# A graph network of four layers: layer 1's normalisation and means moved from VectorE to ScalarE, block ends without GpSimd's drain

## The edit

Every block ends without a drain of GpSimd, and the number of groups whose rows are gathered in the dense part goes from 37 to 36. In layer 1, ScalarE takes each tile's row sum (a copy with an accumulated output), scales it, takes the squares about it with accumulation, and the root. VectorE makes the reciprocal and the offset. ScalarE then writes both copies of a tile's normalised rows at once, with Relu, scale and bias. The means are four scaled copies by ScalarE from PSUM to PSUM, in place of one VectorE product. ScalarE's rounds are written out instead of looped. `inverse` and the sums move to SBUF with two buffers.

```diff
@@ -51,7 +51,7 @@
-EARLY = 37
+EARLY = 36
 LATE_TILES = (EG - EARLY) * TG
...
-        with nc.Block() as block:
+        with nc.Block(no_gpsimd_drain=True) as block:
...
@@ -1260,12 +1260,13 @@
         LEAD = 6
         wrel = sb("l1_wrel", [P, PAIRS, D])
         types = sb("l1_types", [P, 2, WIDE, GS])
-        cen = sb("l1_cen", [P, TG, D])
         h1 = sb("l1_h1", [P, 2, TG, 2, D])
-        squares = sb("l1_squares", [P, TG, D])
-        stats = k.bank[7][:, 0:TG]
-        roots = sb("l1_roots", [P, TG])
-        inverse = k.bank[7][:, TG:2 * TG]
+        unused = sb("l1_unused", [P, 2, D])
+        shift = sb("l1_shift", [P, 2, TG])
+        sums = sb("l1_sums", [P, 2, TG])
+        roots = sb("l1_roots", [P, 2, TG])
+        inverse = sb("l1_inverse", [P, 2, TG])
+        offset = sb("l1_offset", [P, 2, TG])
         z = sb("l1_z", [P, 2, WIDE, GS])
         agg = sb("l1_agg", [P, 2, GS])
         part = k.bank[6][:, 0:TG * D].rearrange("p (t d) -> p t d", d=D)
@@ -1273,15 +1274,17 @@
         wrel_in, types_in = sem("l1_wrel_in"), k.pair_of_sems("l1_types_in", ctx)
         types_shifted = sem("l1_types_shifted")
         gathered, scattered = k.pair_of_sems("l1_gathered", ctx), sem("l1_scattered")
-        ln, sq_done, rooted, inverted = sem("l1_ln"), sem("l1_sq_done"), sem("l1_rooted"), sem("l1_inverted")
-        turned, doubled = sem("l1_turned"), sem("l1_doubled")
+        summed, shifted, squared, rooted, inverted = (
+            sem("l1_" + n) for n in ("summed", "shifted", "squared", "rooted", "inverted"))
+        turned, doubled, eps_made = sem("l1_turned"), sem("l1_doubled"), sem("l1_eps_made")
+        eps = sb("l1_eps", [P, 1])
         z_made, z_used = sem("l1_z_made"), sem("l1_z_used")
-        scanned, rows_done, updated = sem("l1_scanned"), sem("l1_rows"), sem("l1_updated")
+        scanned, rows_done, updated, part_made = sem("l1_scanned"), sem("l1_rows"), sem("l1_updated"), sem("l1_part_made")
 
         def xs(g):
             return k.x_src[:, bass.ds(g.n * TG, TG), :]
 
-        with nc.Block() as block:
+        with nc.Block(no_gpsimd_drain=True) as block:
             @block.sync
             def _(sp):
                 sp.dma_start(wrel[:, :, :], k.rel_rows[:, :].rearrange("(k r) (i o) -> (r i) k o", r=2, o=D)).then_inc(wrel_in, 16)
@@ -1302,13 +1305,15 @@
                         gather_group(pool, g, ((k.x_src, k.x1_table, k.src_idx),), gathered, k.pool_wait)
                     g = r - LEAD
                     if g.within(EG):
-                        scatter_slots(pool, g, k, updated, g.n * 2 + 2, k.x2_table, scattered)
+                        scatter_slots(pool, g, k, updated, g.n + 1, k.x2_table, scattered)
 
                 unrolled(EG, LEAD, step)
                 pool.wait_ge(scattered, EG * TG * 16)
 
             @block.vector
             def _(vec):
+                vec.memset(eps[:, :], LN_EPS).then_inc(eps_made, 1)
+
                 def mask(g, n):
 
                     if not g.within(EG):
@@ -1327,20 +1332,14 @@
 
                     now, done = r.within(EG), (r - 3).within(EG)
                     g = r
-                    n = g.n * 4
-                    if now:
-                        vec.wait_ge(gathered[g.buf], (g.half + 1) * (TG * 16))
-                        vec.tensor_reduce(stats[:, :], xs(g), AX.X, ALU.add).then_inc(ln, 1)
                     mask(r - 1, 0)
-                    if now:
-                        vec.wait_ge(ln, n + 1)
-                        vec.scalar_tensor_tensor(out=cen[:, :, :], in0=xs(r), scalar=float(D),
-                                                 in1=stats[:, :].unsqueeze(2).to_broadcast([P, TG, D]),
-                                                 op0=ALU.mult, op1=ALU.subtract).then_inc(ln, 1)
                     mask(r - 1, 1)
                     if now:
-                        vec.wait_ge(sq_done, g.n + 1)
-                        vec.tensor_reduce(roots[:, :], squares[:, :, :], AX.X, ALU.add).then_inc(ln, 1)
+                        vec.wait_ge(rooted, g.n + 1)
+                        vec.reciprocal(inverse[:, g.buf, :], roots[:, g.buf, :]).then_inc(inverted, 1)
+                        vec.wait_ge(inverted, g.n * 2 + 1)
+                        vec.scalar_tensor_tensor(out=offset[:, g.buf, :], in0=shift[:, g.buf, :], scalar=0.125, in1=inverse[:, g.buf, :],
+                                                 op0=ALU.mult, op1=ALU.mult).then_inc(inverted, 1)
                     g = r - 2
                     if g.within(EG):
                         vec.wait_ge(z_used, (g.n + 1) * PAIRS)
@@ -1351,54 +1350,66 @@
                         vec.tensor_tensor_scan(agg[:, g.buf, :], k.same[:, bass.ds(g.n * GS, GS)], k.bank[3 + g.buf][:, :],
                                                agg[:, (g - 1).buf, GS - 1:GS] if g.from_first() else 0.0,
                                                ALU.mult, ALU.add).then_inc(scanned, 1)
+                    mask(r - 1, 2)
                     g = r - 3
-                    m = g.n * 2
                     if done:
-                        vec.wait_ge(rows_done, g.n + 1)
-                        if g.from_first():
-                            vec.wait_ge(updated, m)
-                        vec.tensor_tensor(part[:, :, :], k.bank[2][:, 0:TG * D].rearrange("p (t d) -> p t d", d=D),
-                                          k.inv_deg1[:, bass.ds(g.n * TG, TG)].unsqueeze(2).to_broadcast([P, TG, D]),
-                                          ALU.mult).then_inc(updated, 1)
-                    mask(r - 1, 2)
-                    if now:
-                        vec.wait_ge(rooted, r.n + 1)
-                        vec.reciprocal(inverse[:, :], roots[:, :]).then_inc(inverted, 1)
-                    if done:
-                        vec.wait_ge(updated, m + 1)
+                        vec.wait_ge(part_made, (g.n + 1) * TG)
                         own = k.x_dst[:, bass.ds(g.n * TG, TG), :]
                         vec.tensor_tensor(own, part[:, :, :], own, ALU.add).then_inc(updated, 1)
-                    if now:
-                        vec.wait_ge(inverted, r.n + 1)
-                        if r.from_second():
-                            vec.wait_ge(turned, (r - 2).n + 1)
-                        scale_rows(vec, ln, cen[:, :, :], inverse[:, :], h1[:, r.buf, :, 0, :])
                     mask(r - 1, 3)
 
                 rounds(vec, EG, 3, step)
 
             @block.scalar
             def _(act):
-                def step(r):
+                act.wait_ge(eps_made, 1)
+
+                def step(r):
+                    g = r - 3
+                    if g.within(EG):
+                        act.wait_ge(rows_done, g.n + 1)
+                        if g.from_first():
+                            act.wait_ge(updated, g.n)
+                        for t in range(TG):
+                            at = g.n * TG + t
+                            act.activation(part[:, t, :], k.bank[2][:, t * D:(t + 1) * D], ACT.Copy,
+                                           scale=k.inv_deg1[:, at:at + 1]).then_inc(part_made, 1)
                     g = r
-                    if g.within(EG):
-                        act.wait_ge(types_in[g.buf], (g.half + 1) * 16)
-                        if g.from_second():
-                            act.wait_ge(z_made, (g - 1).n * MASKS)
-                        for n in range(1, WIDE):
-                            act.activation(types[:, g.buf, n, :], types[:, g.buf, 0, :], ACT.Copy,
-                                           bias=float(-2 * n)).then_inc(types_shifted, 1)
-                    if g.within(EG):
-                        act.wait_ge(ln, g.n * 4 + 2)
-                        act.activation(squares[:, :, :], cen[:, :, :], ACT.Square, scale=0.125).then_inc(sq_done, 1)
-                    g = r
-                    if g.within(EG):
-                        act.wait_ge(ln, g.n * 4 + 3)
-                        act.activation(roots[:, :], roots[:, :], ACT.Sqrt, bias=k.eps_col[:, 0:1]).then_inc(rooted, 1)
-                        act.wait_ge(ln, g.n * 4 + 4)
-                        act.activation(h1[:, g.buf, :, 1, :], h1[:, g.buf, :, 0, :], ACT.Copy).then_inc(doubled, 1)
-
-                rounds(act, EG, 0, step)
+                    if not g.within(EG):
+                        return
+                    rows = xs(g)
+                    act.wait_ge(gathered[g.buf], (g.half + 1) * (TG * 16))
+                    for t in range(TG):
+                        if g.from_first() or t:
+                            act.wait_ge(summed, g.n * TG + t)
+                        act.activation(unused[:, 0, :], rows[:, t, :], ACT.Copy, accum_out=sums[:, g.buf, t:t + 1]).then_inc(summed, 1)
+                    if g.from_second():
+                        act.wait_ge(inverted, (g - 2).n * 2 + 2)
+                    act.wait_ge(summed, (g.n + 1) * TG)
```

(30 more changed lines are left out.)

## The program it belongs to

```python
def _layernorm(x, axis=-1, eps=1e-05):
    m = jnp.mean(x, axis=axis, keepdims=True)
    v = jnp.var(x, axis=axis, keepdims=True)
    return (x - m) / jnp.sqrt(v + eps)
...
def _L1_gnn_ref(node_features, senders, receivers, relation_types, basis, coeff, self_weight, bias):
    ...
    rel_weights = jnp.einsum('rb,bio->rio', coeff, basis)
    src_features = node_features[senders]
    seg_ids = receivers * N_REL + relation_types
    agg = jax.ops.segment_sum(src_features, seg_ids, num_segments=num_nodes * N_REL)
    agg = agg.reshape(num_nodes, N_REL, node_features.shape[1])
    aggregated = jnp.einsum('nri,rio->no', agg, rel_weights)
    ...
    in_degree = jnp.maximum(in_degree, 1.0)
    out = aggregated / in_degree[:, None]
    out = out + node_features @ self_weight
    out = out + bias
    return out
...
    h = jnp.maximum(_layernorm(x, axis=-1), 0.0)
    x = x + _L0_gnn_ref(h, ...)
    h = jnp.maximum(_layernorm(x, axis=-1), 0.0)
    x = x + _L1_gnn_ref(h, src, dst, edge_type_32, ...)
    h = jnp.maximum(_layernorm(x, axis=-1), 0.0)
    x = x + _L2_gnn_ref(h, src, dst, 50000)
    h = jnp.maximum(_layernorm(x, axis=-1), 0.0)
    x = x + _L3_gnn_ref(h, src, dst, 50000, ...)
    return x
```

## Baseline

| | |
|---|---|
| time, median of 3 runs | 2894.01 us (2891.28 to 2904.08) |
| the profiled execution | 2900.17 us, span 2898.5 us |
| busy: PE, DVE, ACT, POOL | 67%, 78%, 31%, 69% |
| mean granted TensorE clock | 0.736 |
| layer 1 | from about 924 to 1581 us of the span |

### Its profile

The page is one execution under the profiler, slowest core; times in us unless marked ns, Lnnn a source line. Parts: engine busy times, 40 slices in busy tenths (PEclk is TensorE's granted clock), DMA queues, the critical chain, the costliest instruction groups (busy, mean ns, idle before and its releaser), DMA issues. The chain is left out here.

```text
span 2898.5 us, 35201 instructions
## 1 busy us (share of the span) xinstructions
PE 1942.6 (67%) x8621; PEld 1177.3 (41%) x8621; DVE 2246.8 (78%) x4626; ACT 892.4 (31%) x1872; POOL 2009.8 (69%) x1778
## 2 busy tenths in 40 slices
PE   2788886999995777777774677777776344666200
PEld 1566654444442222222221577676675122333100
DVE  2899996888885999999996888888886799888300
ACT  0455453555553122121220333333333112222100
POOL 0777774777765566565554688888886777788787
PEclk9988887999997999999998555555555555555555
DMA  5344443222221111111110233433433664122222
GB/s 176 106 130 124 124 130 82 54 63 60 66 58 40 35 34 38 35 40 40 37 40 20 46 48 44 48 46 45 48 44 33 230 230 143 22 8 12 14 15 14
DMA packets 186554, 189.80 MB, mean 65 GB/s; under 512 B 115137, under 2 KB 125641, under 8 KB 186205
## 3 DMA queue, kind: packets, MB, share of 16 engines
q0 software_dynamic: 100352, 52.39, 15.2%
q1 hardware_dynamic: 86137, 136.78, 15.1%
HBM read 115.05 MB, written 83.20 MB: 68 GB/s over the span
## 5 line engine op out<-in xcount | busy, mean ns | idle before, releaser
L1417 PE MATMUL bank<-l_z,l_wrel 128*64 128x512 f32 x1568 | 395.2, 626 | 135.8 <-DVE l_z L1322 135.8
L1322 DVE SCALAR_TENSOR_TENSOR l_z<-l_types,relcol,bank 128x2048 f32<-128x2048 f32 x196 | 458.1, 2338 | 11.6 <-PE bank L1440 10.7
L1714 PE MATMUL bank<-l_v,l_equal 128*128 128x65 f32 x1568 | 346.0, 418 | 50.3 <-DVE l_equal L1580 26.6
L1552 POOL DMA_INDIRECT sum_table<-l_sums,l_add_ring x196 | 310.3, 1583 | 84.4 <-issue 58.2
L1714 PEld LDWEIGHTS bank<-l_v,l_equal 128*128 128x128 f32 x1568 | 338.2, 332 | 68.1 <-issue 68.1
L676 POOL DMA_INDIRECT out_dram<-slots,last_idx x196 | 306.3, 1563 | 66.4 <-issue 63.7
L676 POOL DMA_INDIRECT x_table<-slots,last_idx x196 | 194.8, 994 | 210.6 <-DVE slots L1370 161.9
L671 POOL DMA_INDIRECT slots<-in_x_dram,src_idx x196 | 206.8, 1055 | 156.2 <-issue 127.8
L676 POOL DMA_INDIRECT x_table<-l_x,last_idx x196 | 202.2, 1032 | 93.6 <-issue 55.2
L671 POOL DMA_INDIRECT slots<-sum_table,src_back x196 | 206.8, 1055 | 70.6 <-issue 53.9
L1417 PEld LDWEIGHTS bank<-l_z,l_wrel 128*64 128x64 f32 x1568 | 97.7, 139 | 358.5 <-DVE l_z L1322 234.0
(11 more groups left out here) (273 smaller groups left out, 4356.6 us busy)
## 6 DMA issues: line engine op xcount, KB each, us to landing
x_table<-res SPq DMA_DIRECT2D x96, 256.0 KB
sum_table<-l_zeros SPq DMA_DIRECT2D x49, 292.5 KB
l_types<-type_row SPq DMA_DIRECT2D x49, 256.0 KB, 3.4
l_key_row<-src_row SPq DMA_DIRECT2D x49, 256.0 KB, 3.9
l_node_sums<-sum_table SPq DMA_DIRECT2D x16, 780.0 KB, 6.4
rows<-in_x_dram SPq DMA_DIRECT2D x48, 256.0 KB
l_outs<-x_table SPq DMA_DIRECT2D x16, 768.0 KB, 8.2
out_dram<-l_outs SPq DMA_DIRECT2D x16, 768.0 KB, 4.0
```

Source lines behind the costliest of these rows:

```text
L1322: vec.scalar_tensor_tensor(out=z[:, n % 2], in0=types[:, g.buf], scalar=k.relcol[:, n * WIDE:n * WIDE + 1], in1=k.bank[g.buf][:, :].unsque ...
L1417: pe.matmul(k.bank[3 + g.buf][at:at + D, :], wrel[:, n, :], z[:, n // WIDE % 2, n % WIDE, :], start=n < 2, stop=n >= PAIRS - 2).then_inc(z ...
L1552: pool.indirect_dma_start(k.sum_table[:, :], bass.IndirectOffsetOnAxis(ap=add_ring[:, g.buf, t:t + 1], axis=0), sums[:, g.buf, t, :], None ...
L1714: mm = pe.matmul(k.bank[5 * g.buf][:, t * (D + 1):(t + 1) * (D + 1)], equal[:, u, t * P:(t + 1) * P], v[:, u, :], start=u == 0, stop=u == ...
```

## On the chip

Run time went down by 3.3%.

The changed kernel took 2798.87 us (median of 4 runs, 2795.01 to 2806.77) against 2895.51 us for the kernel before (one run more than in the table ahead): a ratio of 0.9666, interval 0.965 to 0.9682, or 97 us less. The forecast was 2810 us, range 2785 to 2845.

The account below looks back on a forecast made before the run. The prediction took layer 1 to be bound by VectorE. Its terms, 2894 - 76 (rounds) + 5 (TensorE) - 10 (block boundaries), gave 2813 us, stated as 2810 us, range 2785 to 2845.

Parts of the forecast that it names:

- The layer's sum: Layer 1: 1.55 us less per round, 76 us over 49 rounds, with some 5 us given back behind the transposes.
- given back by TensorE: Layer 1: masks come closer behind TensorE's transposes, giving back 0.1 to 0.2 us per round, some 5 us.
- Five operations at 0.33 us: Layer 1, VectorE: row sum, centring, sum of squares, scaled rows and means leave, 0.33 us each, 1.65 us per round.
- The tiny work that came back: Layer 1, VectorE: one 16-element product comes back each round, about 0.1 us.
- The forecast's round of 12.6 us: Layer 1 before the change: each of the 49 rounds takes about 12.6 us.
- ScalarE has room: Layer 1: ScalarE needs 7 to 8.5 us per round, below the new 11; root wanted only after the second mask.
- the case in which ScalarE sets the pace: Layer 1 rival: ScalarE needs 13.5 us per round, giving 2930 us; chance of slower by over 0.5% was 0.04.
- the price of 0.7 us instead of 0.3: Layer 1, ScalarE, in the slower case: self-waiting activations with accumulation cost 0.7 us each instead of 0.3.
- Its eight row transfers: Layer 1, GpSimd: eight row transfers take about 10.2 us of a round and stay just under it.
- The block ends: Barriers between stages: 2 us for each of five boundaries, 10 us; the 7.77 us gap mostly landing and synchronisation.
- its sum of 2813: Whole kernel: 2894 - 76 + 5 - 10 = 2813 us, stated as 2810 since the round may close up more.
- One group of gathers moved: Dense stage to layer 0: worth nothing, since neither stage waits on GpSimd there.

## Review

### Why the prediction was right, and which term was too small

**The main cause.** Layer 1 was bound by VectorE, and work was taken off it: the layer's round went from 12.85 to 11.23 us, and the layer from its first gather to its last scatter from 654.0 to 581.3 us, 73 of the 97 us. That this is VectorE's work is shown by putting it back: four operations of 128x256 a round that nothing reads, on the changed kernel, made the round 12.24 us and the kernel 50 us slower (0.9841 against 0.9666 of the time before). The means' product alone, put back on VectorE, cost 0.31 us a round and about 17 us. The other 24 us are GpSimd's drain at the block ends: the kernel before with only the drain left out took 2867.78 us against 2888.73, a ratio of 0.9917 or 24 us (17 to 31).

**0.33 us for each operation, not 0.41.** The forecast charged each 128x256 operation with the distance between starts, since an operation of 0.41 us overlaps the next. This was right: from start to start the product of the means put back took 0.31 us, and each of the four operations that nothing reads took 0.33. The four together cost 1.01 us a round, not 1.32, since one of them filled a wait that had cost 0.28 us. The Trainium skill, "VectorE: DVE Perf Modes", section "The DRAIN you can't avoid", says that the next operation starts only when the pipeline has emptied, and that one that isn't held starts earlier; here the starts are 0.33 us apart behind a 0.41 us operation, so it is the second case. Its rule "Minimize op *count*, not sems" under "Rules for kernel authors" agrees with both runs as far as the count goes; no run here changed the semaphores alone.

**The layer's sum.** Forecast were 76 us from the rounds less 5 us given back by TensorE, so 71; measured 73. That the two lie so close is in part luck, as several terms were off and nearly cancelled:

- Five operations at 0.33 us were right: 1.65 us a round.
- The tiny work that came back was sized too small. The forecast had one product at 0.1 us. Reciprocal and offset, of which the second waits for the first, put the scan 0.43 us behind the reciprocal's start (1208.78, 1208.99, 1209.21), where the reciprocal alone had moved the next start by 0.09 (1266.40 to 1266.49). That is 0.34 us a round.
- The forecast did not count that VectorE had stood still for ScalarE's squares, 15.1 us in the layer or 0.3 us a round. In the changed kernel ScalarE makes sums, squares and root in a row, and this wait is gone.
- TensorE gave back less: the waits for the transposes went from 10.7 to 13.8 us in all, some 3 us and not 5.
- The head and the tail of the layer gave back 5 us that the forecast did not have. The first reciprocal now comes 10.4 us behind the first gather (8.4 before), because ScalarE's longer chain has nothing to hide behind there. The last scatter ends 31.8 us behind the last reciprocal (29.0 before).

The rounds gained 1.62 us each, 77.5 us over the 48 distances between 49 rounds. The terms of a round give 1.65 - 0.34 + 0.3, less under 0.1 for the transposes, so about 1.55; they close it within 0.1 us. The sizes of the squares' wait and of the tiny chain are read from the traces; no run changed one of them alone. The forecast's round of 12.6 us was too short as well: 616.6 us over 48 distances are 12.85.

**ScalarE has room.** Forecast were 7 to 8.5 us a round, its root wanted only behind the second mask. It was busy for 377 us over the 49 rounds, 7.7 us a round, and its root was ready 2.0 us early. Four more copies, 1.35 us a round together, left the round at 11.23 us and the time at 0.9682, so the case in which ScalarE sets the pace (2930 us) was far off. To reach its 13.5 us a round, the price of 0.7 us instead of 0.3 would have to hold for twelve to sixteen activations; only eight have an accumulated output, and these start 0.38 and 0.48 us apart. The four that write the normalised rows last 480 ns each, for a 128x128 tile with scale and bias from columns. The Trainium skill, "ScalarE: Activation LUTs", section "What ACT_TABLE_LOAD costs", gives 186 ns plus 0.833 ns per element plus about 93 ns for each operand that is a column; its estimate is 479 ns, and this trace agrees with 480. For the means' copies, 128x64 from PSUM to PSUM with one column, the same formula's estimate is 332 ns; the trace has 288, which decides.

**TensorE gives back a little.** The forecast expected 0.1 to 0.2 us a round once the masks closed up behind the transposes. Measured were 0.20 us in one round and 13.8 us in all, where the kernel before already waited 10.7 us: a short wait in nearly every round took the place of about 1 us in one round of five.

**GpSimd stays just under the round.** Its eight row transfers were said to take about 10.2 us. In one round of the changed kernel they run from 1202.72 to 1212.70 us, 10.0 us, and the next waits 1.27 us for VectorE's rows. In two rounds of the kernel before, that wait was 2.5 and 2.8 us. By the room in this round, 1.3 us against ScalarE's 2.0, GpSimd is the next that could set the pace.

**The block ends: the step that failed.** The forecast put 2 us on each of the five boundaries between the six blocks, 10 us, and nothing on the program's end. Taking the drain away alone on the kernel before brought 24 us (0.9917, interval 0.9893 to 0.9941). The traces of before and after show where: 7.6, 6.3 and 4.4 us behind layers 0, 1 and 2, and 4.2 us behind the last scatter. It read the 7.77 us gap as mostly landing and synchronisation; all but 1.50 us of it was the drain. And it counted the wrong places: at the end of the preparation nothing shrank, and at the end of the dense part, where GpSimd had been idle for 28 us, the drain cost nothing. The terms summed to 81 us less, 16 short of the 97 measured. This term is 14 of the 16; layer 1 is the other 2. The 3 us that the forecast took off its sum of 2813, since the round might close up, rested on nothing measured.

**One group of gathers moved.** Said to be worth nothing. With 37 groups gathered in the dense part again instead of 36 the changed kernel took 2796.65 us, 0.9677 (0.9653 to 0.9701) against 0.9666: no difference is shown, and one of a few us is not excluded.

### What to carry to other kernels

On an engine that sets the pace, price an operation by the distance between starts, not by its length, and look for room on the others by when their result is wanted: 7.7 us of work fitted ScalarE's 11.2 us round and still left 2 us in front of the reciprocal. A gap behind the last transfer of a stage is not all landing time; where a program's stages end with GpSimd's transfers, and the transfers are waited for anyway, the drain in the barrier can be worth more (here 24 us over four places) than an operation taken out of every round (0.33 us over 49 rounds, 16 us).

### What the runs showed that was not expected

- A drain of GpSimd at a block's end, right behind indirect DMAs whose landing was already waited for, cost 4.1 to 7.6 us a place in the traces, and 24 us (17 to 31) in the times. Why it differs from place to place is open.
- An activation with an accumulated output is two instructions: 0.26 us for 128x64, or 0.35 with a bias column, and 0.19 us for the read of the accumulator. Eight of them take 3.7 us of a round from first to last (1202.70 to 1206.41 in the timeline, with the scaling of the sums between).
- Two VectorE operations on 128x4 elements of 0.17 us, of which the second waits for the first, start 0.21 us apart, so there the length counts in full. In the kernel before, the operation behind the same reciprocal did not wait for it and started after 0.09 us. Why the scan, which needs neither of the two, still starts 0.22 us behind the second is open.
- A wait costs more than the idle time that its line shows. The 0.20 us in front of a mask took 0.28 us from start to start, as the 0.08 us by which two operations otherwise overlap are lost as well.
